# Sorted expert slots: results stored in slot order, and the two rows of each token gathered and added by indirect DMA

### What is the reference?

```python
def ffn(x, W_gate, b_gate, W_e, b_e):            # x (16, 64, 512), W_e (8, 512, 512)
    logits = x @ W_gate + b_gate                 # 8 experts
    _, top_idx = jax.lax.top_k(logits, 2)
    y_all = jax.nn.relu(jnp.einsum('bsd,edh->bseh', x, W_e) + b_e)
    y = jnp.take_along_axis(y_all, top_idx[..., None], axis=2)
    return y.mean(axis=2)
x = _layernorm(x + ffn(x, W_gate, b_gate, W_e, b_e), axis=-1)
```

### What was edited?

Results of the slots are stored in slot order by plain DMAs that SyncE issues, into a scratch of 21 tiles. When all 21 stores have landed, GpSimd issues 14 indirect DMAs with an adding operation: seven that gather the first row of each token of a tile and add it to x on chip, then seven for the second. VectorE needs no add for tiles 1 to 7; it takes the adds of the back items of tile 0 over from GpSimd. The list of target rows (`y_at`) with its column `which` goes away; the slot numbers in `at` serve as `y_from`. Ahead of the slots, TensorE's order is changed: dense items 0 and 1 come first, then the transposes of tiles 4 to 7, then the gates of all eight tiles (those of tiles 0 to 3 in another PSUM bank), and dense item 3 moves ahead of the list's matmuls. VectorE splits tiles 4 to 7 ahead of choosing for tiles 0 to 3.

```diff
 SP
-            sp.wait_ge(item_done, NF + NS)
-            for i in range(4):
-                sp.wait_ge(scattered[i], 16 * len(range(i, NS, 4)))
-            for t in range(TS):
-                for c in range(2):
-                    sp.dma_start(y_rows[c][:, t, :], yd[(c * TS + t) * P:(c * TS + t + 1) * P, :]).then_inc(y_in[t], 16)
+            for i in range(NS):
+                sp.wait_ge(relu_done, NF + i + 1)
+                sp.dma_start(yd[i * P:(i + 1) * P, :], outs[i % 4]).then_inc(scattered[i % 4], 16)
 PE
-            for t in range(TH):
-                gates(t)
+            for i in range(2):
+                dense(i, FRONT[i])
             for t in LATE:
                 turn_late(t)
-            dense(0, FRONT[0])
-            for t in LATE:
+            pe.wait_ge(top["wg_lo"], 1)
+            for t in range(NT):
                 gates(t)
-            dense(1, FRONT[1])
...
             dense(2, FRONT[2])
+            dense(3, FRONT[3])
             pe.wait_ge(hot, 1)
             for n in range(2 * TS):
-                last = nc.tensor.matmul(GT[:, 0:3 * NS], places[:, n, :], found[:, n, :, :].rearrange("p k s -> p (k s)"),
+                last = nc.tensor.matmul(GT[:, 0:2 * NS], places[:, n, :], found[:, n, :, :].rearrange("p k s -> p (k s)"),
                                         start=(n == 0), stop=(n == 2 * TS - 1))
             last.then_inc(listed, 1)
-            for i in range(3, NF):
+            for i in range(4, NF):
                 dense(i, FRONT[i])
 DVE
+            def add_dense(i):
+                dve.wait_ge(relu_done, NF + NS + i + 1)
+                dve.wait_ge(added, NF + i)
+                v.tensor_tensor(nt.row(0), outs[2 + i % 2], nt.row(0), ALU.add).then_inc(added, 1)
...
+            nt.split_lo(dve, LATE, LATE_BANKS)
             choose(range(TH))
-            nt.split_lo(dve, LATE, LATE_BANKS)
             choose(LATE)
...
             for t in range(TS):
                 dve.wait_ge(y_in[t], 32)
-                dve.wait_ge(y0_added, t + 1)
-                row = nt.row(t + 1)
-                v.tensor_tensor(row, y_rows[1][:, t, :], row, ALU.add).then_inc(y1_added, 1)
-                dve.wait_ge(y1_added, t + 1)
                 nt_out.stats(dve, [t + 1])
 POOL
-            def scatter(s):
-                pool.wait_ge(relu_done, NF + s + 1)
-                nc.gpsimd.indirect_dma_start(yd, bass.IndirectOffsetOnAxis(ap=y_at[:, s:s + 1], axis=0), outs[s % 4], None
-                                             ).then_inc(scattered[s % 4], 16)
+            def add_rows(k, t):
+                if k > 0:
+                    pool.wait_ge(y_in[t], 16)
+                n = k * TS + t
+                nc.gpsimd.indirect_dma_start(nt.row(t + 1), None, yd, bass.IndirectOffsetOnAxis(ap=y_from[:, n:n + 1], axis=0),
+                                             compute_op=ALU.add).then_inc(y_in[t], 16)
...
-            for i in range(NB):
-                add(NF + NS + i, outs[2 + i % 2], NF + i)
+            for i in range(4):
+                pool.wait_ge(scattered[i], 16 * len(range(i, NS, 4)))
             for t in range(TS):
-                add_first(t)
+                add_rows(0, t)
+            for t in range(TS):
+                add_rows(1, t)
```

More of the change, by code:

```diff
@@ L1627, in _ @@
                 experts_lo(i)
-TABLE = {"tiles": TS, "starts": NS + 1, "nth": NS, "places": P, "row_tile": 2 * TS, "row_in": 2 * TS,
-         "which": 2 * TS, "spare": NS}
+TABLE = {"tiles": TS, "starts": NS + 1, "nth": NS, "places": P, "row_tile": 2 * TS, "row_in": 2 * TS}
 def experts(nc, top, nt, nt_out, w_e, b_e, out):
@@ L1652, in experts @@
         flat = top["room"]
-        y_rows = [r[:, 2 * EW:2 * EW + TS * D].bitcast(F32).rearrange("p (t d) -> p t d", t=TS) for r in top["room"]]
         xs = [a[:] for a in top["wkv"]]
@@ L1672, in experts @@
         tile_of = spots[:, used:used + 2 * TS * NS].rearrange("p (n s) -> p n s", n=2 * TS)
-        found = sb("found", [P, 2 * TS, 3, NS], BF16)
+        found = sb("found", [P, 2 * TS, 2, NS], BF16)
         share = sb("share", [P, E])
@@ L1686, in experts @@
         tile_e = sb("tile_e", [1, NS], I32)
-        at_slot = sb("at_slot", [P, 3 * NS])
-        row1, to, spare = sb("row1", [P, NS]), sb("to", [P, NS]), sb("spare", [P, NS])
-        x_at, y_at = sb("x_at", [P, NS], I32), sb("y_at", [P, NS], I32)
+        at_slot = sb("at_slot", [P, 2 * NS])
+        row1 = sb("row1", [P, NS])
+        x_at, y_from = sb("x_at", [P, NS], I32), sb("y_from", [P, 2 * TS], I32)
         def col(name):
@@ L1719, in experts, with gate_bank @@
         y_in = [sem(f"y_in{i}") for i in range(TS)]
-        y0_added, y1_added = sem("y0_added"), sem("y1_added")
         step_d, step_r, guessed, newton = sem("step_d"), sem("step_r"), sem("guessed"), sem("newton")
         row_out, shifted_first = sem("row_out"), sem("shifted_first")
+        def gate_bank(t):
+            return F[2] if t < TH else GT
         block = ctx.enter_context(nc.Block())
@@ L1783, in gates @@
                 hi, lo = nt.cols(0, t), nt.cols(1, t)
+                bank = gate_bank(t)
                 for c in range(C):
-                    nc.tensor.matmul(GT[:, t * 2 * E:(t + 1) * 2 * E], hi[:, c, :], wg[:, c, :], start=(c == 0), stop=False)
-                    last = nc.tensor.matmul(GT[:, t * 2 * E:t * 2 * E + E], lo[:, c, :], wg[:, c, 0:E], start=False,
+                    nc.tensor.matmul(bank[:, t * 2 * E:(t + 1) * 2 * E], hi[:, c, :], wg[:, c, :], start=(c == 0), stop=False)
+                    last = nc.tensor.matmul(bank[:, t * 2 * E:t * 2 * E + E], lo[:, c, :], wg[:, c, 0:E], start=False,
                                             stop=(c == C - 1))
@@ L1821, in slots @@
                 last.then_inc(item_done, 1)
-            pe.wait_ge(top["wg_lo"], 1)
-            for t in range(TH):
-                gates(t)
+            for i in range(2):
+                dense(i, FRONT[i])
             for t in LATE:
                 turn_late(t)
-            dense(0, FRONT[0])
-            for t in LATE:
+            pe.wait_ge(top["wg_lo"], 1)
+            for t in range(NT):
                 gates(t)
-            dense(1, FRONT[1])
             pe.wait_ge(counted, 1)
@@ L1940, in choose @@
                 a, b, n = ts[0], ts[-1] + 1, len(ts)
-                parts = GT[:, 0:2 * NT * E].rearrange("p (t k e) -> p t k e", t=NT, k=2)
+                parts = gate_bank(a)[:, 0:2 * NT * E].rearrange("p (t k e) -> p t k e", t=NT, k=2)
                 rows, wins, even = logits[:, a:b, :], beats[:, a:b], ties[:, a:b]
@@ L1981, in mark @@
                 chain.link(v.scalar_tensor_tensor(place[:], place[:], -float(P), taken, ALU.mult, ALU.add))
-                for k, name in enumerate(("row_tile", "row_in", "which")):
+                for k, name in enumerate(("row_tile", "row_in")):
                     v.tensor_tensor(found[:, :, k, :], tile_of,
@@ L1998, in lists @@
                 dve.wait_ge(listed, 1)
-                chain.link(v.tensor_copy(at_slot[:], GT[:, 0:3 * NS]))
-                tile, inside, which = [at_slot[:, k * NS:(k + 1) * NS] for k in range(3)]
+                chain.link(v.tensor_copy(at_slot[:], GT[:, 0:2 * NS]))
+                tile, inside = [at_slot[:, k * NS:(k + 1) * NS] for k in range(2)]
                 chain.link(v.scalar_tensor_tensor(row1[:], tile, float(P), inside, ALU.mult, ALU.add))
                 v.tensor_scalar(x_at[:], row1[:], -1.0, 0.0, ALU.add, ALU.max).then_inc(rows_listed, 1)
-                chain.link(v.scalar_tensor_tensor(to[:], which, float(TS * P), row1[:], ALU.mult, ALU.add))
-                chain.link(v.scalar_tensor_tensor(spare[:], to[:], 0.0, col("spare"), ALU.is_equal, ALU.mult))
-                v.scalar_tensor_tensor(y_at[:], spare[:], -1.0, to[:], ALU.add, ALU.add).then_inc(rows_listed, 1)
+                v.tensor_scalar(y_from[:], at[:].rearrange("p k t -> p (k t)"), -1.0, None, ALU.add).then_inc(rows_listed, 1)
             nt.stats(dve, [NT - 1])
@@ L2040, in _ @@
                 bias_of(NF + NS + i, e)
+                if i > 0:
+                    add_dense(i - 1)
+            add_dense(NB - 1)
             for t in range(TS):
                 dve.wait_ge(y_in[t], 32)
-                dve.wait_ge(y0_added, t + 1)
-                row = nt.row(t + 1)
-                v.tensor_tensor(row, y_rows[1][:, t, :], row, ALU.add).then_inc(y1_added, 1)
-                dve.wait_ge(y1_added, t + 1)
                 nt_out.stats(dve, [t + 1])
@@ L2135, in program @@
             "xd": nc.dram_tensor("x_rows_scratch", (TS * P, D), F32, kind="Internal").ap(),
-            "yd": nc.dram_tensor("y_rows_scratch", ((2 * TS + NS) * P, D), F32, kind="Internal").ap(),
+            "yd": nc.dram_tensor("y_rows_scratch", (NS * P, D), F32, kind="Internal").ap(),
             **{name: ctx.enter_context(nc.semaphore(name)) for name in ("xd_in", "tab_in", "wg_hi", "wg_lo")},
@@ L2177, in tables @@
```

(2 more changed lines are left out.)

### What does the profiler show before the change?

How to read it: one execution, slowest core, us unless ns; L and a number is a source line. 1 busy time by engine, 2 the same in 40 slices (tenths; PEclk the granted TensorE clock), 3 DMA queues, 4 the chain that set the end, 5 groups by cost and what they waited for, 6 DMA issues and landing times. The chain is left out here.

```text
span 924.5 us, 14063 instructions
## 1 busy us (share of the span) xinstructions
PE 859.3 (93%) x4912; PEld 701.9 (76%) x4912; DVE 509.7 (55%) x876; ACT 415.6 (45%) x775; POOL 413.0 (45%) x418
## 2 busy tenths in 40 slices
PE   7699999998999999999999999999999978889980
PEld 5588887886788888888888788888888757768860
DVE  6978888786445344344344344344344368664437
ACT  6656665854533433433433433433433543423321
POOL 4777778871341241241241241241241456266545
PEclk9799999999999999999999999999999987799995
DMA  9241111212120120120120120120130214535444
GB/s 322 65 127 35 36 35 24 81 36 72 46 69 1 46 69 1 45 68 0 45 68 0 45 68 0 45 68 0 45 102 0 79 58 160 193 103 171 149 155 153
DMA packets 32508, 66.74 MB, mean 72 GB/s; under 512 B 4688, under 2 KB 4944, under 8 KB 32080
## 3 DMA queue, kind: packets, MB, share of 16 engines
q1 hardware_dynamic: 29104, 55.15, 19.4%
q0 software_dynamic: 3360, 11.01, 3.7%
HBM read 52.52 MB, written 9.44 MB: 67 GB/s over the span
## 5 line engine op out<-in xcount | busy, mean ns | idle before, releaser
L67 PE MATMUL cR<-room_hi,room_lo 128*128 128x512 f32 x496 | 195.7, 394 | 3.6 <-issue 2.1
L69 PE MATMUL cR<-room_hi 128*128 128x512 f32 x496 | 194.3, 392 | 0.0
L68 PE MATMUL cR<-room_lo,room_hi 128*128 128x512 f32 x496 | 194.1, 391 | 0.0
L1590 POOL TENSOR_TENSOR room_lo<-raw,room_hi 128x512 fp32r<-128x512 f32 x60 | 75.7, 1296 | 119.1 <-ACT room_hi L1361 119.1
L1595 POOL TENSOR_TENSOR c_probs<-c_probs,c_mx 128x1024 f32<-128x1024 f32 x16 | 30.6, 1910 | 204.0 <-DVE c_mx L1510 204.0
L1471 DVE TENSOR_TENSOR room_lo<-cR,room_hi 128x512 fp32r<-128x512 f32 x60 | 41.5, 692 | 128.1 <-ACT room_hi L1367 128.1
L67 PEld LDWEIGHTS cR<-room_hi,room_lo 128*128 128x128 f32 x496 | 93.7, 189 | 23.3 <-issue 4.2
L69 PEld LDWEIGHTS cR<-room_hi 128*128 128x128 f32 x496 | 93.7, 189 | 19.7
L68 PEld LDWEIGHTS cR<-room_lo,room_hi 128*128 128x128 f32 x496 | 93.8, 189 | 19.1
L1367 ACT ACTIVATE room_hi<-cR 128x512 fp32r<-128x512 f32 x60 | 35.9, 598 | 131.4 <-PE cR L69 131.4
L1471 DVE TENSOR_TENSOR room_lo<-cO,room_hi 128x512 fp32r<-128x512 f32 x64 | 41.2, 686 | 47.5 <-ACT room_hi L1408 47.5
(11 more groups left out here) (307 smaller groups left out, 2097.7 us busy)
## 6 DMA issues: line engine op xcount, KB each, us to landing
raw<-in_w_q SPq DMA_DIRECT2D x32, 256.0 KB, 2.8
raw<-in_w_d SPq DMA_DIRECT2D x32, 256.0 KB, 2.8
raw<-in_w_e SPq DMA_DIRECT2D x5, 1024.0 KB, 5.3
room_hi<-room_hi SPq DMA_DIRECT2D x32, 128.0 KB, 2.3
raw<-in_w_kv SPq DMA_DIRECT2D x16, 256.0 KB, 2.9
raw<-in_w_qkv SPq DMA_DIRECT2D x12, 256.0 KB, 4.8
raw<-in_w_e SPq DMA_DIRECT2D x12, 256.0 KB, 3.6
x_tok<-in_x_rows SPq DMA_DIRECT2D x1, 2048.0 KB, 10.6
```

Of the source, the lines that this page charges most:

```text
L67: nc.tensor.matmul(out, ll, rh, start=start, stop=False)
L68: nc.tensor.matmul(out, lh, rl, start=False, stop=False)
L69: return nc.tensor.matmul(out, lh, rh, start=False, stop=stop)
L1590: nc.gpsimd.tensor_tensor(dst, raw[:, n, :], hi.bitcast(F32), ALU.subtract).then_inc(w_lo, 1)
```

### What were the times without the change?

| what | before |
|---|---|
| median of 3 runs | 926.06 us (925.61 to 927.95) |
| profiled execution: time, span | 926.33 us, 924.5 us |
| PE busy | 859.3 us (93%) |
| DVE, ACT, POOL busy | 509.7, 415.6, 413.0 us |
| granted TensorE clock, 780 to 800 us, 800 to 820 us | 0.71, 0.86 |
| PE busy in 800 to 820 us, in 820 to 840 us | 15.70, 18.69 us |
| an indirect gather, issue to landing (median, 860 us on) | 3.8 us |
| a plain load of 256 KB of results back, issue to landing (median) | 5.0 us |

### What happened to the run time?

Change in run time: +0.98%.

The kernel with the change takes 936.23 us (933.68 to 938.68, 6 runs) against 925.92 us before (925.11 to 927.95): a ratio of 1.0098, 95% interval 1.0081 to 1.0115. It is about 9 to 10 us slower.

What follows compares the result with a forecast made beforehand. TensorE was taken to bound the slots, and the results' way back to x the tail. 926.1 - 1 (ahead of the slots) + 3 (tail), with a little of the slower transfer, gave 928.0 us, range 922.5 to 934.0.

Steps and rivals of the forecast that it cites:

- The direction: Whole kernel: slower than before, mainly by about 3 us lost in the tail; chance 0.52 of slower by over 0.3%.
- The price of an adding DMA: Tail: GpSimd issues one indirect DMA every 1.25 us (0.97 plus 0.30), so 14 take 17.5 us, to about 910.2.
- a slower transfer: Tail: adding DMAs move bytes at half the plain rate, 1.6 us each, so transfer sets the pace; another 3 us lost.
- the tenth adding DMA: Tail: brings the second row of tile 3, issued by 905.2 us; Newton then starts at 912.5 instead of 909.73.
- the 3.8 us of landing: Tail: the DMA for tile 3's second row, issued by 905.2 us, has landed by about 909.
- 3.4 us for statistics and root: Tail, behind tile 3's landing: statistics of tiles 3 and 0 and the root's start add 3.4 us before Newton.
- a gain of 1 us: Ahead of the slots: TensorE's changed order, with dense item 3 and the gates moved, gains about 1 us.
- dense item 3 filled TensorE's wait for the marks: Ahead of the slots: moved item 3 fills about 2.8 of the 4.1 us TensorE waits for the list's marks.
- the missing cover: Ahead of the slots: dense item 3, once moved, no longer covers TensorE while the first gather lands; no size given.
- the gates were to run at the higher clock behind dense work: Ahead of the slots: gates placed later in TensorE's order run at a higher clock; part of about 1 us gained.
- The last store in slot order: Start of the tail: a plain store lands about as soon as the last scatter, which was issued at 890.53 us.
- The start of the adding DMAs: Tail: the adding DMAs start at about 892.7 us, where the first load was back at 893.35 before.

### Why was the prediction wrong, and where it was right?

The prediction was 928.0 us with a range of 922.5 to 934.0; the kernel took 936.23 us, against 925.92 us before. The direction (slower, by the tail) was right, the size was not.

**Main cause.** GpSimd takes 1.55 us to issue an indirect DMA that adds, plus 0.30 us to the next one, and 14 of them stand one behind another after the last slot's store: 14 x 1.85 = 25.9 us. With the addition taken off the same 14 DMAs, so that they overwrite x with the rows, GpSimd took 0.95 us for most of them, the first started 16.7 us ahead of the last instead of 24.1 us, and the kernel took 927.45 us, a ratio of 1.0004 to the kernel before where the whole change has 1.0098. Counted from the first load of the experts' stage, which is the same point of the program in all kernels, the end came 8.3 us sooner, 7.4 of them from the shorter row of issues.

**The price of an adding DMA.** The prediction took it from indirect DMAs that only move rows, 0.97 plus 0.30 us, and wrote 1.25 us each and 17.5 us in all. This term was mis-sized: 1.85 us each and 25.9 us in all, 8.4 us too little. (Its own rows give 0.97 plus 0.30 = 1.27 us; plain gathers in the same place did come 1.25 us apart in most cases.) The kernel had no adding DMA before, so the trace had no row for it, and the gather's row was used as if the operation made no difference. The Trainium skill, in "DMA: Bandwidth & Descriptors", section "Anatomy of one DMA", calls the generation of descriptors a "small, variable" part of a DMA's fixed time. No run here splits the issue time into its parts; 1.55 us on GpSimd for each DMA, 14 in a row, was not small, and the measurement decides.

**Issue or transfer.** The prediction named a slower transfer as a second possibility, estimated at 1.6 us per DMA from half the plain rate; its sum of 926.1 - 1 + 3 = 928.1 us leaves nothing for it. The transfer did turn out slow, 1.8 us of the DMA engines' time for 256 KB with the addition against 0.93 us without. But it was not what paced the tail: with adding DMAs of half the width, and so half the bytes, the issues stayed 1.85 us apart and the kernel took 935.29 us. An adding DMA lands 5.8 us after its issue begins, against 3.7 us for a plain one and 3.8 us for an adding one of half the width; but of these 2 us only 0.6 reached the end, as at half the width the Newton steps of tiles 0 to 3, which GpSimd begins behind its fourteenth issue, ended last. The two prices, 1.85 and 1.8 us, are so close that a faster issue alone would, by these numbers, have met the transfer at once; no run tried it.

**Which path ends last.** The prediction followed tiles 0 to 3: the tenth adding DMA, statistics, Newton steps on GpSimd from 912.5 us. Those began at 920.7 us, when VectorE had the root's start ready (920.6) and GpSimd was through with its own fourteenth issue (920.9); the prediction had no term for GpSimd being busy with the issues for tiles 4 to 7. With 1.85 us between issues the last DMA, for tile 7, is what ends the kernel: it landed at 925.3 us, and the norm of tiles 4 to 7 then took until the end at 934.0 us. ScalarE had finished tiles 0 to 3 and waited 0.9 us for it. From the first of the 14 to the Newton steps the prediction counted 19.8 us. With plain gathers it took 17.95 us: the prediction had counted the 3.8 us of landing from the end of an issue, where the rows count from its start, and 3.4 us for statistics and root where 2.5 passed. These terms were 1.9 us too long in all, which offset a part of what the price of an issue was short.

**The work ahead of the slots.** The prediction expected a gain of 1 us; the trace shows a loss of 1.3 us up to the last matmul, and with the old order alone put back that loss was gone: the last matmul's result was taken 116.0 us behind the stage's first load, against 116.2 before and 117.5 with the whole change (that kernel took 934.1 us, a ratio of 1.0075). Two steps failed. First, dense item 3 filled TensorE's wait for the marks, as said, but it was then missing behind the list: TensorE waited 3.2 us for the first gather, after which the granted clock was 0.54 for the next 5 us and 0.78 for another 5, at first near the lower of its two levels, 1.2 GHz. Before the change TensorE also waited, 4.1 us for the marks, and the clock fell to 0.51 (813.2 to 815.7 us), but it was full again before the slots began; in the changed kernel the first slots ran at the lower clock. The prediction saw the missing cover but gave it no price. With item 3 put back behind the list's matmuls 1.0 of the 1.3 us returned. The fall of the clock behind an idle stretch agrees with the Trainium skill, "TensorE: Matmul & The Clock Gate", Part 1: "the default state is throttled, and activity releases the throttle". Second, the gates were to run at the higher clock behind dense work. For some 42 of their 64 small matmuls they did, one every 0.11 us; from 796.4 us on they came every 0.21 us, at a granted clock of 0.51, the level of 1.2 GHz. Before, 25 of the 64 had come at the slower pace, so only a few were sped up. The list gained nothing: the first gather was issued 34.1 us behind the stage's first load both before (814.79 us) and after (816.21 us). Timeline of TensorE after, around the fall:

```profile
796.28 0.25 PE L1785 MATMUL eG<-wg,room_lo 128*128 128x8 f32 x1
796.39 0.29 PE L1784 MATMUL eG<-wg,room_hi 128*128 128x16 f32 x1
796.54 0.36 PE L1785 MATMUL eG<-wg,room_lo 128*128 128x8 f32 x1
796.75 0.36 PE L1784 MATMUL eG<-wg,room_hi 128*128 128x16 f32 x1
```

**What held.** The last store in slot order did land about as soon as the last scatter had (2.0 us against 2.8 from the start of the issue; over all 21 a store took 3.4 us in the median, a scatter 2.8), and moving them to SyncE neither slowed nor sped up the slots, which TensorE bounds. The start of the adding DMAs was right to about a microsecond: 892.7 us predicted, which is 112.0 us behind the stage's first load; 113.2 us measured, and 111.7 us with the old order.

**The sum.** Predicted: 1 us gained ahead of the slots and 3 us lost behind, with a little more. Found: 1.3 us lost up to the last matmul and 6.8 us behind it, 8.1 us in all. The medians are 10.3 us apart; the ratio of 1.0098 stands for 9.1 us. The stage's first load alone came 1.4 us later in the profiled run of the changed kernel, in code that is the same in both; over the profiled runs of this study it came at any point between 779.9 and 785.2 us. What of the last 2 us is chance between two sets of runs is left open.

### What carries over to other kernels?

Price every new form of an instruction by a row of its own form: an indirect DMA that adds is not a gather with an addition for free, it cost GpSimd 1.55 us instead of 0.95 and the DMA engines about twice the time. Work that hides behind nothing, here the way back of the results behind the last slot's store, should be counted as number of issues times interval, and kept short: 14 plain loads that SyncE issued 0.5 us apart, with the adds on two idle engines, were 7 us faster. And when an item is moved to fill one wait, look at which wait it covered where it stood; an idle stretch of TensorE is paid twice, once as the wait and once at the lower clock behind it, and here the second price was larger where the slots came right behind the wait.

### What did the runs show that was not expected?

- The issue time of an adding indirect DMA does not depend on its bytes: 1.55 us for 128 rows of 2 KB and for 128 rows of 1 KB. It goes with more packets, 144 per DMA at either width against 80 for a gather of the same rows. That the packets or their descriptors are what takes GpSimd the extra 0.6 us fits these numbers but was not tested by itself.
- The DMA engines were 96.5% busy at 141 GB/s with full-width adding DMAs; plain loads of the same scratch before the change moved 323 GB/s on the mean of 896 to 906 us, at 90.9% busy. A busy queue alone does not say that it sets the pace: at half the width it was 50.5% busy and the interval did not move.
- The Trainium skill, "DMA: Bandwidth & Descriptors", section "SWDGE vs HWDGE vs iDMA", says that accumulating in a DMA is to be had from GpSimd only, where software builds the descriptors. The trace agrees in that all 14 ran through the software queue (q0); so such a plan takes its issue time from GpSimd.
